# Row sums of an edge mask as one-hot products on TensorE inside the first pass of a graph layer

**Profile.** The page is one execution under the profiler, slowest core; times in us unless marked ns, Lnnn a source line. Parts: engine busy times, 40 slices in busy tenths (PEclk is TensorE's granted clock), DMA queues, the critical chain, the costliest instruction groups (busy, mean ns, idle before and its releaser), DMA issues. The chain is left out here.

```text
span 22093.8 us, 169337 instructions
## 1 busy us (share of the span) xinstructions
PE 4195.7 (19%) x40127; PEld 3349.2 (15%) x40127; DVE 11655.4 (53%) x30742; ACT 4618.3 (21%) x6161; POOL 13296.2 (60%) x14057
## 2 busy tenths in 40 slices
PE   2666400000003100033000251000540002560001
PEld 2444300000002100022000251000530002520001
DVE  7888633323332488874555574454745454723333
ACT  0444300000000488841000250000630001610000
POOL 0677677767774566634777416777147775117775
PEclk7888755555555555555555675555765555755555
DMA  3111122212221244423666563333744334722221
GB/s 131 45 48 45 47 53 53 51 48 53 51 53 28 76 149 150 150 98 96 191 189 188 184 242 94 103 103 97 260 132 105 104 103 130 275 101 52 51 53 37
DMA packets 1356382, 2328.45 MB, mean 105 GB/s; under 512 B 973753, under 2 KB 987628, under 8 KB 1343772
## 3 DMA queue, kind: packets, MB, share of 16 engines
q1 hardware_dynamic: 876668, 1339.96, 18.5%
q0 software_dynamic: 447392, 568.69, 11.9%
q10 hardware_dynamic: 32256, 419.08, 4.7%
HBM read 1339.42 MB, written 987.31 MB: 105 GB/s over the span
## 5 line engine op out<-in xcount | busy, mean ns | idle before, releaser
L1167 POOL DMA_INDIRECT rows<-table,index x4704 | 4440.9, 944 | 2006.5 <-issue 1500.0
L2238 POOL DMA_INDIRECT rows<-table,index x4704 | 4501.5, 957 | 1534.7 <-issue 1504.3
L1189 DVE TENSOR_TENSOR_SCAN rows<-keep,carry,rows 128x28 f32<-128x28 f32 x10752 | 1930.7, 257 | 4015.3 <-DMA rows<-table,index 4015.3
L2292 DVE TENSOR_TENSOR_SCAN own<-keep,carry,fill 128x28 f32<-128x28 f32 x10752 | 1930.6, 264 | 766.6 <-DMA fill<-fill 766.6
L1003 POOL DMA_INDIRECT src_spare<-send,rank_i x1568 | 1508.9, 962 | 1082.3 <-DVE rank_i L917 595.5
L1244 POOL DMA_INDIRECT rows<-scanned,index x588 | 558.2, 949 | 2125.0 <-ACT index L1232 1947.7
L1660 POOL DMA_INDIRECT rows<-table,index x1568 | 1484.1, 947 | 533.1 <-issue 488.4
L1270 PE MATMUL extra<-carry,spills 128*128 128x64 f32 x1176 | 270.6, 423 | 6592.8 <-DVE spills L1253 6592.8
L2303 DVE TENSOR_TENSOR fill<-rows,own 128x1792 f32<-128x1792 f32 x168 | 339.5, 2021 | 2114.1 <-DMA rows<-table,index 2114.1
L1270 PE MATMUL extra<-mask_carry,spills 128*128 128x1 f32 x588 | 130.9, 351 | 6405.8 <-DVE spills L1253 6405.8
L2224 ACT ACTIVATE index<-from_dst 128x28 int32 x168 | 38.0, 226 | 5874.6 <-DVEq L2308 5766.2
(11 more groups left out here) (362 smaller groups left out, 16072.7 us busy)
## 6 DMA issues: line engine op xcount, KB each, us to landing
scanned<-sums ACTq DMA_DIRECT2D x56, 4620.0 KB
rows<-table,index POOLq DMA_INDIRECT x10976
scanned<-rows SPq DMA_DIRECT2D x168, 896.0 KB
fill<-fill SPq DMA_DIRECT2D x168, 896.0 KB, 9.9
xrows<-rows SPq DMA_DIRECT2D x168, 896.0 KB
rows<-xrows SPq DMA_DIRECT2D x168, 896.0 KB, 4.6
low<-low_maps SPq DMA_DIRECT2D x168, 896.0 KB
scanned<-sums ACTq DMA_DIRECT2D x168, 896.0 KB
```

Of the source, the lines that this page charges most:

```text
L1167: pool.indirect_dma_start(out=rows[s][:, k, :], out_offset=None, in_=table, in_offset=at_rows(index[s][:, k:k + 1])).then_inc(c.gathered[s ...
L1189: st.mark(nc.vector.tensor_tensor_scan(rows[s][:, :, f], keep[s][:], rows[s][:, :, f], carry[:, f:f + 1], ALU.mult, ALU.add))
L2238: pool.indirect_dma_start(out=rows[s][:, k, :], out_offset=None, in_=c.table2, in_offset=at_rows(index[s][:, k:k + 1])).then_inc(c.gathere ...
L2292: st.mark(nc.vector.tensor_tensor_scan(own[:, :, f], keep[s][:], fill[s][:, :, f], carry[:, f:f + 1], ALU.mult, ALU.add))
```

**Timings so far.**

| what | value |
| --- | --- |
| measured, median of 3 runs | 22078.99 us |
| profiled execution, its own time | 22095.81 us |
| its span | 22093.8 us |
| busy: VectorE (DVE) | 11655.4 us (53%) |
| busy: GpSimd (POOL) | 13296.2 us (60%) |
| busy: ScalarE (ACT) | 4618.3 us (21%) |
| busy: TensorE products (PE) | 4195.7 us (19%) |
| granted TensorE clock, mean | 0.573 of full speed |

**Task.**

```python
for l in range(3):
    f1 = relu(x[row] @ nb_W[l] + nb_b[l])
    f2 = relu(x[col] @ self_W[l] + self_b[l])
    h = relu(concatenate([f1, f2], axis=1) @ att1_W[l] + att1_b[l])
    log_alpha = (h @ att2_W[l] + att2_b[l])[:, 0]
    mask = clip(sigmoid(log_alpha) * (ZETA - GAMMA) + GAMMA, 0.0, 1.0)
    rowsum = segment_sum(mask, row, num_segments=n) + 1e-06
    d_inv_sqrt = clip(rowsum ** (-0.5), 0.0, 10.0)
    vals = mask * d_inv_sqrt[row] * d_inv_sqrt[col]
    x = segment_sum(vals[:, None] * x[col], row, num_segments=n)
    out = out + x
```

**Modification.**

`edge_logits` makes the mask of each half step as soon as its logits are there: ScalarE takes the sigmoid, VectorE scales and clips it. VectorE then makes two one-hots for the 28 edges, of the row node's low 7 bits (`own_low`) and of its high bits, the latter multiplied by the mask (`masked`), and TensorE adds their products up in a PSUM tile `row_sums` of 128 low digits by 98 high digits. `norms_of` makes the norms and the pieces from that tile; the norms are turned back to the order of nodes, over a store and a load, while `weighted_sum` runs. The separate mask phase, the one-column `node_sums`, `split_norm` and the store of the scan go. For room in SBUF the maps of the first layer have one buffer in place of two, and the second pass's `sums` lie in `y`. `column_lists` also makes the digits of the row nodes, once.

```diff
-def edge_logits(c, l, order, logit):
+def edge_logits(c, l, order, mask, row_sums):
 ...
+        iota = c.ps("iota", [P, P], ctx=ctx)
+        nothing = c.sb("nothing", [P, P], ctx=ctx)
+        own_low = c.sb("own_low", [P, K, P], ctx=ctx)
+        masked = c.sb("masked", [P, K, NC], ctx=ctx)
         if maps:
-            low = [c.sb(f"low{s}", [P, K * P], BF16, ctx) for s in range(2)]
-            high = [c.sb(f"high{s}", [NC, K * P], BF16, ctx) for s in range(2)]
-        per = 2 * (D + 4)
+            low = c.sb("low", [P, K * P], BF16, ctx)
+            high = c.sb("high", [NC, K * P], BF16, ctx)
 ...
+                def squash(i, s):
+                    here = bass.ds(2 * K * i + s * K, K)
+
+                    act.wait_ge(c.computed[s].sem, c.computed[s].at(i + 1))
+                    nc.scalar.activation(mask[:, here], mask[:, here], ACT.Sigmoid, bias=c.b2[l][:])\
+                        .then_inc(c.compared.sem, 1)
+
+                stage(0, 0)
+                with act.Fori(0, EIT - 1) as i:
+                    stage(i, 1)
+                    squash(i, 0)
+                    stage(i + 1, 0)
+                    squash(i, 1)
+                stage(EIT - 1, 1)
+                squash(EIT - 1, 0)
+                squash(EIT - 1, 1)
 ...
-                            sp.wait_ge(c.moved_in[s].sem, c.moved_in[s].at(32 * i))
+                            sp.wait_ge(c.moved_in[1 - s].sem, c.moved_in[1 - s].at(32 * i + 32 * s))
                             sp.sem_inc(c.sp_turn.sem, 1)
-                            sp.dma_start(low[s][:], everywhere(c.lows_d, at, P)).then_inc(c.fetched[s].sem, 16)
-                            sp.dma_start(high[s][:], everywhere(c.highs_d, at, NC)).then_inc(c.fetched[s].sem, 16)
+                            sp.dma_start(low[:], everywhere(c.lows_d, at, P)).then_inc(c.fetched[s].sem, 16)
+                            sp.dma_start(high[:], everywhere(c.highs_d, at, NC)).then_inc(c.fetched[s].sem, 16)
 ...
+            @block.tensor
+            def _(pe):
+                pe.wait_ge(c.dve_gave.sem, c.dve_gave.at(1))
+                pe.sem_inc(c.pe_turn.sem, 1)
+                nc.tensor.matmul(row_sums[:, 0:NC], nothing[:], nothing[:, 0:NC], start=True, stop=False,
+                                 skip_group_check=True)
+                with pe.Fori(0, 2 * EIT) as t:
+
+                    pe.wait_ge(c.summed.sem, c.summed.at(t + 1))
+                    pe.sem_inc(c.pe_turn.sem, 1)
+                    for k in range(K):
+                        last = nc.tensor.matmul(row_sums[:, 0:NC], own_low[:, k, :], masked[:, k, :],
+                                                start=False, stop=False, skip_group_check=True)
+                    last.then_inc(c.tallied.sem, 1)
+                nc.tensor.matmul(row_sums[:, 0:NC], nothing[:], nothing[:, 0:NC], start=False, stop=True,
+                                 skip_group_check=True).then_inc(c.pe_gave.sem, 1)
 ...
-                        st.then(nc.vector.tensor_reduce(logit[:, bass.ds(2 * K * i + s * K, K)], fill[s][:], AX_X, ALU.add))
+                        here = bass.ds(2 * K * i + s * K, K)
+                        st.then(nc.vector.tensor_reduce(mask[:, here], fill[s][:], AX_X, ALU.add))
                         dve.sem_inc(c.computed[s].sem, 1)
+
+                        dve.wait_ge(c.tallied.sem, c.tallied.at(2 * i + s))
+                        nc.vector.tensor_tensor(own_low[:], spread(c.src_low[:, here][:, :, None], [P, K, P]),
+                                                spread(iota[:][:, None, :], [P, K, P]), ALU.is_equal)
+
+                        dve.wait_ge(c.compared.sem, c.compared.at(2 * i + (s + 1)))
+                        st.then(nc.vector.tensor_scalar(mask[:, here], mask[:, here], ZETA - GAMMA, GAMMA, ALU.mult, ALU.add))
+                        st.then(nc.vector.tensor_scalar(mask[:, here], mask[:, here], 0.0, 1.0, ALU.max, ALU.min))
+                        for k in range(K):
+                            this = bass.ds(2 * K * i + (s * K + k), 1)
+                            last = nc.vector.tensor_scalar(masked[:, k, :], iota[:, 0:NC], c.src_high[:, this],
+                                                           mask[:, this], ALU.is_equal, ALU.mult)
+                        last.then_inc(c.summed.sem, 1)
 ...
+def column_lists(c, order):
 ...
+                for to, op, by in ((c.src_high, ALU.arith_shift_right, LOGB), (c.src_low, ALU.bitwise_and, P - 1)):
+                    st.then(nc.vector.tensor_scalar(part[:], recs[:, :, 0], by, None, op))
+                    st.then(nc.vector.tensor_copy(to[:], part[:]))
 ...
-def split_norm(c, norm, pieces):
 ...
+def norms_of(c, row_sums, by_digits, pieces):
+
+
+    with ExitStack() as ctx:
+        rest = c.sb("rest", [P, NC], ctx=ctx)
+
+        def work(nc, st, by_act):
+            st.then(nc.vector.tensor_scalar(by_digits[:], row_sums[:, 0:NC], 1e-6, None, ALU.add))
+            by_act(ACT.Sqrt, by_digits[:], by_digits[:])
+            st.then(nc.vector.reciprocal(by_digits[:], by_digits[:]))
+            st.then(nc.vector.tensor_scalar(by_digits[:], by_digits[:], 0.0, 10.0, ALU.max, ALU.min))
+            st.then(nc.vector.tensor_copy(pieces[:, 0, :], by_digits[:]))
+            st.then(nc.vector.tensor_tensor(rest[:], by_digits[:], pieces[:, 0, :], ALU.subtract))
+            st.then(nc.vector.tensor_copy(pieces[:, 1, :], rest[:]))
+            st.then(nc.vector.tensor_tensor(rest[:], rest[:], pieces[:, 1, :], ALU.subtract))
+            st.then(nc.vector.tensor_copy(pieces[:, 2, :], rest[:]))
+
+        vector_phase(c, work)
 ...
-        sums = [c.sb(f"sums{s}", [P, K, D], ctx=ctx) for s in range(2)]
+        sums = [y[:, K * s:K * s + K, :] for s in range(2)]
 ...
+                act.wait_ge(c.pe_gave.sem, c.pe_gave.at(1))
+                nc.scalar.activation(blocks[:], turn[:], ACT.Copy).then_inc(c.act_gave.sem, 1)
 ...
+            @block.gpsimd
+            def _(pool):
+
+                pool.wait_ge(c.act_gave.sem, c.act_gave.at(1))
+                pool.dma_start(c.norm_d.rearrange("(h l) -> h l", l=P), blocks[:]).then_inc(c.moved_by_pool.sem, 16)
+                pool.wait_ge(c.moved_by_pool.sem, c.moved_by_pool.at(16))
+                pool.dma_start(norm[:].rearrange("p c a -> p (c a)"), c.norm_d.rearrange("(p n) -> p n", n=NC))\
+                    .then_inc(c.moved_by_pool.sem, 16)
+                pool.wait_ge(c.moved_by_pool.sem, c.moved_by_pool.at(32))
+
             @block.tensor
             def _(pe):
+                nc.tensor.transpose(turn[:], by_digits[:], c.ident[:]).then_inc(c.pe_gave.sem, 1)
 ...
+        column_lists(c, order)
         vector_phase(c, lambda nc, st, by_act: st.then(nc.vector.tensor_copy(whole(y), whole(c.x))))
         for l in range(N_LAYERS):
             edge_halves(c, l, order, y)
-            edge_logits(c, l, order, mask)
             with ExitStack() as ctx2:
-                scan = c.sb("scan", [P, EC], ctx=ctx2)
-
-                def masks(nc, st, by_act):
-                    by_act(ACT.Sigmoid, mask[:], mask[:], c.b2[l][:])
-
-                    st.then(nc.vector.tensor_scalar(mask[:], mask[:], ZETA - GAMMA, GAMMA, ALU.mult, ALU.add))
-                    st.then(nc.vector.tensor_scalar(mask[:], mask[:], 0.0, 1.0, ALU.max, ALU.min))
-                    st.then(nc.vector.tensor_tensor_scan(scan[:], order.keep[:], mask[:], 0.0, ALU.mult, ALU.add))
-                    st.then(nc.vector.tensor_copy(mask_carry[:], scan[:, EC - 1:EC]))
-
-                vector_phase(c, masks, [(c.mask_d[0:EP, :].rearrange("(p j) a -> p (j a)", j=EC), scan[:])])
-            node_sums(c, order, c.mask_d, mask_carry, norm)
-            def norms(nc, st, by_act):
-                flat = norm[:].rearrange("p c a -> p (c a)")
-                st.then(nc.vector.tensor_scalar(flat, flat, 1e-6, None, ALU.add))
-                by_act(ACT.Sqrt, flat, flat)
-                st.then(nc.vector.reciprocal(flat, flat))
-                st.then(nc.vector.tensor_scalar(flat, flat, 0.0, 10.0, ALU.max, ALU.min))
-
-            vector_phase(c, norms)
-            split_norm(c, norm, pieces)
-            weighted_sum(c, order, mask, pieces, c.scanned, c.carry)
+                row_sums = c.ps("row_sums", [P, 512], ctx=ctx2)
+                edge_logits(c, l, order, mask, row_sums)
+                norms_of(c, row_sums, by_digits, pieces)
+            weighted_sum(c, order, mask, pieces, by_digits, norm, y, c.scanned, c.carry)
```

More of the change, by code:

```diff
@@ L2210, in edge_logits @@
         w2 = c.ps("w2", [P, D], ctx=ctx)
+        iota = c.ps("iota", [P, P], ctx=ctx)
+        nothing = c.sb("nothing", [P, P], ctx=ctx)
+        own_low = c.sb("own_low", [P, K, P], ctx=ctx)
+        masked = c.sb("masked", [P, K, NC], ctx=ctx)
         if maps:
-            low = [c.sb(f"low{s}", [P, K * P], BF16, ctx) for s in range(2)]
-            high = [c.sb(f"high{s}", [NC, K * P], BF16, ctx) for s in range(2)]
-        per = 2 * (D + 4)
```

(75 more changed lines are left out.)

**Predicted.** GpSimd's gathers were taken to bound the first pass, hiding VectorE's new work. Replacing the 156 us stretch by a tail gains about 110 us a layer, 330 for three, less about 10 for digits: 21,750 us, from 21,670 to 21,960.

**After the run.** Run time went down by 1.5%.

The kernel after the change took 21748.04 us (median of 4 runs, 21732.78 to 21760.25), the kernel before 22077.86 us on the same chip (median of 4 runs): a ratio of 0.9849, 95% interval 0.9832 to 0.9866, 329.8 us less. The profiled execution after has a span of 21758.4 us, 335.4 less than the one before.

A forecast was written before the change was run, and what follows sets the result against it.

The forecast's parts named there:

- The bound: First pass of the third stage: GpSimd's gathers limit it at 35.9 us a half step, VectorE having 17.2 us of slack.
- The new work: VectorE in each half step of the first pass: one-hots and two short operations add some 12 us, held by 17.2.
- The main cause: Between the first pass's last reduction and the weighted sum: a serial stretch of 156 us a layer goes.
- The tail: After the first pass, not hidden: 12 us on VectorE, 19 on TensorE and 15 for the norms, in place of the stretch.
- The term of TensorE: 28 float32 products of 98 columns: at most 19 us a half step, from 385 ns and 287 ns for the weights.
- The norms' 15 us: Last part of the unhidden work after the first pass: making the norms, 15 us by the author's estimate.
- the added digits: Added columns of digits, made once: a cost of about 10 us.
- The way to slower: Masked one-hots at 0.6 us instead of 0.26 overrun VectorE's slack by about 4 us: near 22,400 us; slower given 0.08.

**Why the prediction was right, and where it erred.**

**The bound, right.** It was said that GpSimd's gathers set the first pass and that VectorE had 17.2 us of waits in each half step of 35.9 us. The gathers took 957 ns before and 956 after, and the passes of the second and third layer 1948.1 us before and 1948.2 and 1948.3 after.

**The new work, hidden as forecast.** About 12 us a half step were forecast on VectorE, and 12.4 came (3.9 for the low digits, 8.1 for the masked one-hots, where 7.3 had been given as the most, 0.4 for scale and clip). With both one-hots left out, those passes took 1947.7 and 1948.1 us, so they cost nothing there. With 28 more one-hots, 8.1 us where 4.6 were left on average, the half step grew to 38.9 us and the kernel to 22,368 us in the one run, slower than before the change.

**The main cause, right.** The gain is the serial stretch between the two passes: 155.9 to 156.6 us a layer before, 26.5 to 27.3 after, 388.5 us in all. With the old scan, store and one-column gather put back and the whole change kept, the kernel took 22190.33 us, 442 more than the changed one and 94 more than the original measured beside it.

**The tail, mis-sized.** The prediction put 46 us in place of the stretch: 12 on VectorE, 19 on TensorE and 15 for the norms. They were 12.8, 8.7 and 5.0 (in the second layer 15329.5 to 15342.3, to 15351.0, to 15356.0). The term of TensorE was wrong in two ways: it added weight load and product, whose records overlap in the trace, and took one record for a product, where the trace has two (9408 for 4704). With two counted, its sum would have been 38 us, above the half step, and would have made TensorE the limit; the 28 products took 8.2 to 9.8 us. So the bound of 19 held by luck. The norms' 15 us were an estimate with no row beside it. Before the change the way from the end of the one-column node sums (15563.9) to the second pass (15579.5) took 15.6 us, with a store, a load and a turn on it that no longer stand there. So the stretch gave 129.5 us a layer and not 110, some 58 us more in all.

**The first layer, not foreseen.** The sum took the half steps of all layers alike. In the first one, which also makes and stores the maps, the pass grew from 2004.8 to 2027.3 us. It was 2003.2 us without the one-hots, though the single map buffer stayed, and with both VectorE waited at most 0.15 us ahead of the maps. So the growth comes from VectorE being later. By the trace it lies in GpSimd's pauses, 13 in a pass and 52.3 us in all where they had been 28.1: at six of them the maps' store, now issued later, came 0.3 us ahead of the last gather before the pause, and they took 6.3 us, the seven others 2.1. That this meeting is the cause is read from the trace and not tested by itself.

**The total.** 21,750 us forecast, 21748.04 measured. The forecast's own terms, 330 us gained and 10 lost to the added digits, give 21,759; it took 9 less without saying why. Against these terms the stretch gave 58 us more and the digits cost 6 to 7 us, while the first layer took 22 us more and, in the profile after, the second passes 10 and an end which no edit touches 15. These misses nearly cancel, and so the closeness is luck; the bound and the cause are what held.

**The way to slower, whose condition didn't hold.** It was feared that an operation with two scalars at addresses from the loop's register takes 0.6 us, a figure that no row or run shows. 28 of them took 8.14 us, 0.29 each; 28 more with fixed addresses took 8.14 us as well. Its sum was a little off too: 20.8 us less 17.2 is 3.6, some 600 us over 168 half steps, where it wrote 4 and 650.

**What to carry to other kernels.**

Where one engine's issue sets a pass and another waits in each step, a separate phase that can be done piece by piece on the waiting engine is worth its whole serial length, less what its last piece leaves behind. Count the waits that are left per step: here 4.6 us on average. Ten more one-hots, 2.96 us, fitted in for nothing in the passes that make no maps, while 28 more, 8.14 us, made the kernel slower than it had been. And check each layer or pass that has transfers of its own by itself, since work that is hidden still moves what comes behind it.

**What the runs showed of the hardware.**

- In the first layer VectorE also makes bfloat16 maps, from SBUF to SBUF. The 96 gathers that overlap these operations after the change took 1.49 us each on average, the others of that pass 0.946. VectorE's one-hots, which read the row of numbers (`iota`) from PSUM, left the gathers alone: in the second layer's pass the 592 that overlap them took 944 ns, the others 946. The Trainium skill, page "SBUF — State Buffer", section "Who interferes with whom", says that when VectorE runs in a two-port mode it contends with GpSimd for a shared pair of ports, and that the one that issues first holds the pair for its whole instruction while the other waits. The trace agrees as far as it goes: in the first layer a gather that starts at 10743.07, 0.35 us after the first of two map operations, takes 1.99 us and ends 0.1 us after the second; which mode these operations run in the trace doesn't show. The Trainium skill, page "VectorE: DVE Perf Modes", section "Why PSUM operands drop a tier", says that an operand in PSUM keeps an instruction out of the two-port mode. The unchanged gathers under the one-hots fit that too, but no run here has the row of numbers in SBUF.
- 28 float32 products of 128 by 128 by 98, each with weights of its own, took 8.2 to 9.8 us in one go, 9.0 on average, about 0.32 us each with the weights' load, at a granted clock of 0.59 to 0.60 of full speed. Their records have means of 339 and 254 ns and there are two of each per product, so the records overlap and can't be added up.
- GpSimd pauses ahead of the 114th gather of 128 rows in a pass and of every 112th from there: about 2.1 us in the layers without maps, and 6.2 to 6.3 us where a store of the maps had been issued 0.3 us ahead of the last gather of the half step before.
- A part of the kernel that no edit touches took 2691 to 2720 us in six profiles, so differences under some 30 us of the whole are read from the stretches, not from one profile's span.
